# A decoder layer on one core: the 58 identity transposes in TensorE's waits at the opening of the cross-attention part are left out

### What does this kernel compute?

```
x = x + attn(layernorm(x))                  # 16 heads, slot attention with cumulative logsumexp
x = x + cross(layernorm(x), ctx, pos, pos)  # per sequence, 32 heads of 8, axial rope
x = x + ffn(layernorm(x))                   # router, top 2 of 8 experts, and a shared expert

# cross
q = (x @ Wq).reshape(b, n, 32, 8);  k, v = split(ctx @ Wkv)
q, k = axial_rope(q, pos), axial_rope(k, pos)
w = softmax(einsum('bqhd,bkhd->bhqk', q, k) * scale)
out = einsum('bhqk,bkhd->bqhd', w, v) @ Wout + bout

# ffn
scores = sigmoid(xt @ gate_w.T);  top_scores, sel = top_k(scores, 2)
h_e = silu(r @ w1[e].T) * (r @ w3[e].T);  out_r += h_e @ w2[e].T   # r: tokens scaled by score
out = silu(xt @ sw1.T) * (xt @ sw3.T) @ sw2.T + out_r
```

### What does the change do?

The dictionary is emptied, so that the loop that reads it issues nothing. Waits and order of all other steps are the same.

```diff
-KEEP_CLOCKED = {("G", 2, 2): 15, ("AT", 0, 0): 2, ("OUT", 0, 0): 4, ("HT", 0, 0): 26, ("GT", 0, 0): 6, ("T", 0, 0): 5}
+KEEP_CLOCKED = {}
```

### What does the profiler show before the change?

How to read it: one execution, slowest core, us unless ns; L and a number is a source line. 1 busy time by engine, 2 the same in 40 slices (tenths; PEclk the granted TensorE clock), 3 DMA queues, 4 the chain that set the end, 5 groups by cost and what they waited for, 6 DMA issues and landing times. The chain is left out here.

```text
span 600.9 us, 14099 instructions
## 1 busy us (share of the span) xinstructions
PE 572.0 (95%) x4404; PEld 483.3 (80%) x4404; DVE 489.8 (82%) x1150; ACT 353.8 (59%) x1136; POOL 285.9 (48%) x324
## 2 busy tenths in 40 slices
PE   5989999999999999999999999997889999999997
PEld 5868888888888888888888888976767777777786
DVE  6999978977977986987987888786788878877775
ACT  4438566657657567556655676764755565465552
POOL 3366854845754663764575656745852211211000
PEclk9999999999999999999999999999999999999999
DMA  8200201100100200200200000235111011011000
GB/s 278 71 0 9 82 0 38 53 2 17 70 0 0 87 0 0 87 0 0 87 1 0 19 3 1 89 94 206 39 38 46 20 64 46 26 58 47 2 11 19
DMA packets 17009, 25.64 MB, mean 43 GB/s; under 512 B 2880, under 2 KB 12608, under 8 KB 16832
## 3 DMA queue, kind: packets, MB, share of 16 engines
q1 hardware_dynamic: 16960, 25.03, 12.5%
HBM read 17.55 MB, written 1.05 MB: 31 GB/s over the span
## 5 line engine op out<-in xcount | busy, mean ns | idle before, releaser
L947 POOL TENSOR_TENSOR sa_qt<-sa_rope_cos,sa_rope_sin 128x512 f32<-128x512 f32 x32 | 41.2, 1288 | 45.8 <-DVE sa_rope_sin L798 42.5
L884 ACT ACTIVATE sa_v<-bank 128x256 f32<-128x256 f32 x64 | 24.5, 383 | 61.6 <-PE bank L268 61.6
L857 ACT ACTIVATE sa_ex<-sa_okb,sa_minus_top 128x64 f32<-128x64 f32 x128 | 42.9, 339 | 24.9 <-DVE sa_minus_top L750 24.8
L266 PE MATMUL bank<-ht_hi,sa_qk_hi 128*128 128x512 f32 x128 | 55.1, 431 | 1.3 <-DVE sa_gate L803 0.9
L947 POOL TENSOR_TENSOR sa_kt<-sa_rope_cos,sa_rope_sin 128x512 f32<-128x512 f32 x32 | 41.3, 1290 | 27.9 <-DVE sa_rope_sin L798 27.9
L266 PE MATMUL bank<-sa_vg_hi,ht_hi 128*128 128x512 f32 x128 | 52.9, 414 | 0.5 <-DVE sa_rope_sin L798 0.5
L268 PE MATMUL bank<-sa_vg_hi,ht_lo 128*128 128x512 f32 x128 | 50.5, 395 | 0.0
L267 PE MATMUL bank<-sa_vg_lo,ht_hi 128*128 128x512 f32 x128 | 50.5, 394 | 0.0
L268 PE MATMUL bank<-ht_hi,sa_qk_lo 128*128 128x512 f32 x128 | 50.5, 394 | 0.0
L1536 DVE TENSOR_REDUCE xf_neg_top<-bank 128x4 f32<-128x512 f32 x64 | 40.8, 682 | 11.8 <-PE bank L1414 11.7
L267 PE MATMUL bank<-ht_lo,sa_qk_hi 128*128 128x512 f32 x128 | 50.2, 392 | 0.0
(11 more groups left out here) (208 smaller groups left out, 1824.6 us busy)
## 6 DMA issues: line engine op xcount, KB each, us to landing
sa_qk_raw<-in_wqk SPq DMA_DIRECT2D x8, 512.0 KB, 3.5
sa_vg_raw<-in_wvg SPq DMA_DIRECT2D x8, 512.0 KB, 3.3
sa_wo_raw<-in_wo SPq DMA_DIRECT2D x8, 256.0 KB, 2.7
xf_kt<-xf_rot_hi SPq DMA_DIRECT2D x16, 128.0 KB, 2.1
xf_qt<-xf_rot_hi SPq DMA_DIRECT2D x16, 128.0 KB, 2.1
xf_w_raw<-in_w SPq DMA_DIRECT2D x2, 640.0 KB, 6.2
xf_w_raw<-in_w SPq DMA_DIRECT2D x1, 1152.0 KB, 7.4
xs<-in_x SPq DMA_DIRECT2D x2, 512.0 KB, 4.5
```

The costliest lines, as they stand in the source:

```text
L266: pe.matmul(out, w_hi, m_hi, start=first, stop=False)
L857: ins = act.activation(ex[:, s, u, :], okb[:, s, u, :], ACT.Exp, bias=minus_top[:, s, u:u + 1], accum_out=total[:, buffer_of(i, g, 4), u:u ...
L947: pool.tensor_tensor(dst[:, h, c * HALF:(c + 1) * HALF], rope_cos[:, s, :], rope_sin[:, s, :], ALU.add).then_inc(roped, 1)
```

### What were the times without the change?

| what | before |
|---|---|
| time, median of three runs | 602.58 us |
| span of the profiled execution | 600.9 us |
| granted TensorE clock, mean over the span | 1.000 |
| TensorE busy | 572.0 us (95%) |
| VectorE busy | 489.8 us (82%) |
| ScalarE busy | 353.8 us (59%) |
| GpSimd busy | 285.9 us (48%) |
| identity transposes at L1373 | 58, from 417.5 to 438.5 us, 272 ns median each |

### What happened to the run time?

The kernel needs nearly the same time, 0.27% more.

The kernel without the 58 transposes took 605.04 us (median of 22 executions, 602.42 to 607.38), the kernel before 602.71 us (22 executions, 602.30 to 605.56). The medians lie 2.33 us apart, the means, 604.94 and 603.27 us, about 1.7 us. The ratio of the two kernels is 1.0027, with a 95% interval of 1.0016 to 1.0038: it is slower. The executions of the kernel before fall into groups (12 at 602.30 to 602.75 us, 9 at 603.65 to 604.19 us, one at 605.56 us), so its median depends on which group is the larger.

A forecast was written before the change was run, and what follows sets the result against it. The prediction took TensorE to bound the kernel from 443 us on, but not the opening before it. A lower clock's +2.7 us less 0.85 us gave +1.8 us, so 604.4 us, range 601.4 to 606.6 us.

The forecast's parts named there:

- the 15 transposes held TensorE back for up to 0.85 us: At 417.48 us: they hold TensorE until 419.18 us while ScalarE idles 0.85 us; up to that returns, the whole direct gain.
- leaving out the 15 has no price: At 417.48 us: leaving these out was counted only as a gain of up to 0.85 us, with no clock fall there.
- the long gap brings the clock down: From about 428.9 to 432.14 us TensorE would do nothing for 3.2 us, and the clock falls to its lower level.
- the loss hangs on the 26 transposes: Ahead of the normalised tokens: without these the clock falls, costing about 2.7 us there and in the stretch from 443 us.
- the 2.7 us of the forecast: Lower clock's whole cost: 1 to 1.2 us for token transposes and gate product, about 1.5 us from 443 us on.
- TensorE does not bound the opening: Up to about 443 us: from 431 us GpSimd is busy for all 6.50 us, TensorE only for 4.70 us.
- what is late at about 443 us stays late: From 443 us TensorE is busy 7.00 of 7.00 us; a later start or slower run is not given back.
- the token transposes and the gate product at the lower level: Transposes (0.44 us) and six overlapping matmuls of about 0.28 us, ahead of the routing: 1 to 1.2 us more at half clock.
- 1.5 us, for some 3 us at the lower level: Stretch from 443 us: if the lower clock lasts some 3 us into it, about 1.5 us more.
- The term that was off: At 417.48 us: up to 0.85 us won back without the 15 transposes, subtracted from the clock's cost.
- the sum had 1.8 us: Whole kernel: about 2.7 us lost to the lower clock, less 0.85 us won back, so 1.8 us slower.

### Why was the forecast right, and where its steps were not?

The fillers stand in six waits of TensorE: 15 ahead of the transposes of the rotated key (at about 417 us), 2 and 4 ahead of the output projection and the step before it, 26 ahead of the transposes of the normalised tokens (at about 429 us), and behind these 6 ahead of the gate product and 5 ahead of the first expert's transpose. Left open, the wait of the 15 is 1.93 us long, that of the 26 3.28 us.

**The main cause.** Without the 58 identity transposes TensorE's granted clock falls from 1.00 to 0.50 in its waits at the opening of the cross-attention part, and then stays low into the stretch from about 443 us, in which TensorE has no waits. In the profiled execution the mean clock was 0.980 (before 1.000), it stood at 0.50 from about 432 to 448 us, and the span was 604.9 us (before 600.9 us). The times of the 22 executions follow their clocks, from 602.6 us at 0.991 to 606.8 us at 0.980. Of two kernels that differ in 11 transposes behind the long wait, the one that has them took 603.43 us and the other 605.10 us, and in their profiles the clock of the dense stretch is 1.00 and 0.50. The forecast was 604.4 us (601.4 to 606.6 us), slower; measured were 605.04 us against 602.71 us.

**That the 15 transposes held TensorE back for up to 0.85 us, and that this is the whole direct gain: right.** With only these 15 left out, an execution whose clock held spanned 599.9 us instead of 600.9 us, and the rotated key's transposes began at 418.22 us instead of 419.18 us; 0.16 us of each was there ahead of the wait, so about 0.8 us came back. The fastest executions, 601.72 us against 602.45 us, differ by 0.73 us.

**That leaving out the 15 has no price: wrong for the profiled execution, open for the rest.** The forecast let the clock fall only in the long gap of the 26. In the profiled execution it fell in the gap of the 15 as well (0.77 from 416 to 420 us, 0.50 from 420 to 424 us), and the output projection began 1.58 us late instead of early. With the 15 alone left out, three of 12 executions lost clock, down to 0.988, and took up to 606.86 us; the other nine took 601.72 to 603.15 us. These three weren't traced, the kernel before beside them also reached 606.05 us, and over all 12 no loss shows (ratio 0.9993, 0.9973 to 1.0013). The same wait of 1.93 us, on the same instruction, ended at the lower level in one traced execution and at the full one in three others (1.94 us in one of these). The Trainium skill, page "TensorE: Matmul & The Clock Gate", section "Part 1: The HAM clock gate", says that the hardware's view of activity is "free-running" and does not restart with the kernel; the four executions agree with that, but show nothing of the mechanism.

**That the long gap brings the clock down: right.** In the profiles of all five kernels without the 26 the clock fell between 428 and 436 us; with them it did not, up to the gate product.

**That the loss hangs on the 26 transposes: wrong in the main.** This is the step that the experiments changed most. With only the 26 left out the kernel took 603.55 us, against 603.13 us for the kernel before beside it (ratio 1.0006, 0.9998 to 1.0015); by the fastest executions, 603.29 us against 602.34 us, they are worth about 0.95 us, by themselves, not the 2.7 us of the forecast. In the profiled execution with all 58 out, the delay did grow from 1.64 us behind this gap to 4.0 us at the end, but there the 11 behind the gap were missing too. With only the 26 put back it took 604.78 us, 1.65 us more than the kernel before beside it, where with none it was 2.33 us more; put back beside the 15 they brought 605.10 us down to 604.17 us. What decides, where the 26 are missing, is whether something behind the gap brings the clock back before the dense stretch. With the 15 alone kept the kernel took 605.10 us; with the 15 and the 11 transposes that lie behind the gap (6 ahead of the gate product, 5 ahead of the first expert's transpose) it took 603.43 us, though the clock fell in the same gap. In the profile of the former the clock was 0.50 from 444 to 448 us, in that of the latter 1.00. The forecast gave the transposes other than the 15 and the 26 no part in the clock.

**That TensorE does not bound the opening, and that what is late at about 443 us stays late: the first right in part, the second right.** A fall behind the gate product cost nothing in one trace (below), but the fall in the gap of the 15 made the output projection 1.58 us late. The 2.23 us of delay at the next sequence's transposes (443.76 us instead of 441.53 us) was never won back.

**The terms of the sum.** For the token transposes and the gate product at the lower level it put 1 to 1.2 us and counted the upper end; from the start of the former to the end of the latter it was 3.29 us after (433.78 to 436.65 + 0.42) and 2.37 us before, so 0.92 us more, of which the waits behind them gave back about 0.3 us. For the dense stretch it put 1.5 us, for some 3 us at the lower level, a length that no row gave it; the low level lasted 4.2 us there (444.69 to about 448.9 us) and the delay grew from 2.23 us to 3.93 us, so 1.7 us. The first term came out too large, the second a little too small, and that they add up is partly luck. The term that was off was the 0.85 us, which in this execution turned into a loss of 1.58 us, and so the profiled execution is 4.0 us longer where the sum had 1.8 us. That the median is only 2.33 us above before is because most executions lose less clock than this one; the fastest of the 22, 602.42 us, lost 0.12 us against the fastest of before. The forecast had one path and no such spread, so its nearness to the median is in part luck too.

**What a low clock costs depends on where it falls.** Two traced falls of about 3.4 us each, one with the 17 short ones left out and one with the 15 cut to 7: between 434 and 440 us, where TensorE waits for the routing on VectorE, the next sequence's transposes began at 441.57 us instead of 441.53 us, no cost; between 442 and 446 us the work went from 0.7 us early to 0.78 us late, 1.5 us. The Trainium skill, page "TensorE: Matmul & The Clock Gate", section "Terms", prices low time at about that time x (1 - K/N), where K/N is the share of the clock that is let through; at this level that is half of it. By the executions with all 58 left out it was 4.2 us for 13 us of low time (606.8 - 602.6 us, from 11 to 24 us), about a third, and the two falls lie at none and at almost half. So here the page's price was an upper bound.

**What stays open.** How many of the 22 executions fell in the gap of the 15 isn't known: only one was seen in a trace. Where the kernel with the 26 alone lost its time in executions of up to 608.38 us wasn't traced either, nor were the 2 and the 4 tried by themselves. The kernel before also shows a mean clock under 1.000 in 54 of 80 executions beside the experiments (median 604.0 us at 0.997, 602.6 us at 1.000). In one profile, of the kernel with the 15 alone, the clock fell at 408 to 412 us, ahead of everything that was changed, and moved all that follows by 1.3 us. That this is also what parts the executions of the kernel before is likely, but wasn't traced.

### What carries over to other kernels?

Work that nobody reads can be worth its place if it fills TensorE's waits ahead of a stretch that TensorE bounds; judge it by the granted clock in that stretch and not by the idle time that it fills. A few matmuls between the last wait and the dense stretch (11 here, 1.67 us) can do as much as a long run in the longest gap (26 here, 0.4 us beside all the others and 0.9 us beside the 15, by medians). Such fillers should end before the data comes: the 15 ended 0.8 us too late, and in the executions that kept their clock that much came back without them. Where executions scatter like this, compare their fastest and their means beside their medians, and look at the clock of each.

### What did the runs show of the hardware that was not expected?

- The clock fell without a long wait ahead of it. With the 17 short ones left out it went to 0.88 and 0.50 from 434 to 438 us, while TensorE had been busy for 0.93 of 2.00 us and 1.29 of 2.00 us and its longest wait there was 0.87 us.
- The fall is not the same from execution to execution of one program: with the 15 alone left out, 12 executions ranged from a mean clock of 0.988 to 1.000, and from 601.72 to 606.86 us. Single executions of such kernels can't be compared without their clocks.
- At the lower level a matmul's own time in the profile grows by half (0.28 to 0.42 us for the gate product), while the starts of such matmuls in a row go from 0.12 us to 0.22 us apart.
